# Gathers of expert outputs for the second layer: plain copies summed by VectorE for six token tiles, and a new order of weight preparation, roots and projections

**Trace summary.** One profiled execution on the slowest core, in us unless ns is written; L12 is line 12 of the kernel. 1 busy time (PEld: TensorE's weight loads), 2 busy tenths in 40 slices (PEclk: granted clock), 3 DMA queues, 4 the chain that ended last, 5 costly groups with the idle time before them and its releaser, 6 DMA issues.

```text
span 1509.5 us, 30358 instructions
## 1 busy us (share of the span) xinstructions
PE 1294.1 (86%) x10660; PEld 829.6 (55%) x10674; DVE 896.4 (59%) x1865; ACT 629.5 (42%) x1066; POOL 308.6 (20%) x336
## 2 busy tenths in 40 slices
PE   6878899999999999986759999999972868768997
PEld 3446677777777877764424444444531656424443
DVE  5776455555565555668653555544332665578886
ACT  3445344444444444442314444444431333236664
POOL 2443000000000000000012233333267853010000
PEclk9997999999999999996779999999995869789999
DMA  5111343524435352422315767865268520000000
GB/s 181 68 66 43 100 178 138 200 105 174 142 127 204 135 185 109 156 85 89 124 70 178 257 227 257 303 242 170 98 125 133 85 43 3 2 1 8 21 21 32
DMA packets 44238, 184.26 MB, mean 122 GB/s; under 512 B 8688, under 2 KB 9200, under 8 KB 36368
## 3 DMA queue, kind: packets, MB, share of 16 engines
q0 software_dynamic: 21280, 95.41, 20.3%
q1 hardware_dynamic: 19440, 75.41, 14.3%
q10 hardware_dynamic: 3456, 12.58, 2.3%
HBM read 135.65 MB, written 47.73 MB: 121 GB/s over the span
## 4 chain that ended last, share of the span: by engine, by line
PE 55%; DVE 18%; issue 13%; POOL 7%; ACT 4%; DMA 2%; DVEq 1%; ACTq 0%; POOLq 0%; SPq 0%
PE ps L929 14%; PE ps L931 13%; PE ps L930 13%; POOL h L506 3%; PE ps L1036 3%; PE ps L1019 3%; PE ps L1255 2%; DVE ff L1976 2%; DVE amf L1983 1%; PE ps L1120 1%; PE ps L1052 1%; POOL rt_out L466 1%; PE ps L1348 1%; PE ps L1366 1%; POOL qraw L539 1%
## 5 line engine op out<-in xcount | busy, mean ns | idle before, releaser
L929 PE MATMUL ps<-nT_hi,wa_hi 128*128 128x368 f16 x448 | 147.9, 330 | 11.8 <-DVE wa_lo L1395 8.1
L930 PE MATMUL ps<-nT_lo,wa_hi 128*128 128x368 f16 x448 | 147.3, 329 | 0.0
L931 PE MATMUL ps<-nT_hi,wa_lo 128*128 128x368 f16 x448 | 147.0, 328 | 0.1
L496 POOL DMA_INDIRECT xg<-xrow,idx x61 | 61.4, 1007 | 276.7 <-PE ps L1120 121.5
L1559 DVE TENSOR_TENSOR a<-sq,E 92x368 f32<-92x368 f32 x64 | 31.7, 534 | 136.3 <-ACT sq L694 136.3
L1731 DVE SCALAR_TENSOR_TENSOR nrm<-ps,xg,nrm 128x256 f32<-128x256 f32 x61 | 29.5, 484 | 133.3 <-ACT nrm L737 112.1
L930 PE MATMUL ps<-wa_lo,nT_hi 128*92 128x128 f16 (+1 forms) x560 | 107.1, 235 | 0.0
L929 PE MATMUL ps<-wa_hi,nT_hi 128*92 128x128 f16 (+1 forms) x560 | 107.1, 235 | 0.0
L931 PE MATMUL ps<-wa_hi,nT_lo 128*92 128x128 f16 (+1 forms) x560 | 107.1, 235 | 0.0
L929 PE MATMUL ps<-wide,xT 128*128 x244 | 93.6, 383 | 12.9 <-issue 8.2
L491 POOL DMA_DIRECT2D wsp<-we_sp x16 | 8.6, 539 | 446.6 <-DVE we_sp L1395 446.6
(11 more groups left out here) (302 smaller groups left out, 3326.1 us busy)
## 6 DMA issues: line engine op xcount, KB each, us to landing
we_st<-in_we POOLq DMA_DIRECT2D x16, 1536.0 KB, 6.8
wsp<-we_sp POOLq DMA_DIRECT2D x16, 1536.0 KB, 5.4
wide<-wsp SPq DMA_DIRECT2D x16, 1536.0 KB
yslot<-yt POOLq DMA_DIRECT2D x61, 256.0 KB
wq_st<-in_ffq SPq DMA_DIRECT2D x24, 512.0 KB, 6.0
wq_st<-in_ffq ACTq DMA_DIRECT2D x24, 512.0 KB
wide<-in_wa SPq DMA_DIRECT2D x10, 1024.0 KB, 4.8
xt<-in_x SPq DMA_DIRECT2D x12, 512.0 KB, 3.5
```

The costliest lines, as they stand in the source:

```text
L496: pool.indirect_dma_start(Q["xg"][:, g % 4, :].bitcast(U32), None, xrow, bass.IndirectOffsetOnAxis(ap=idx[:, g:g + 1], axis=0)).then_inc(x ...
L929: nc.tensor.matmul(dst, lhs[0], rhs[0], start=start, stop=False)
L930: nc.tensor.matmul(dst, lhs[0], rhs[1], start=False, stop=False)
L931: return nc.tensor.matmul(dst, lhs[1], rhs[0], start=False, stop=stop)
```

**Old kernel.**

| what | before |
|---|---|
| median of 3 runs | 1509.93 us (1509.91 to 1511.84) |
| the profiled execution's own time, and its span | 1511.43 us, 1509.5 us |
| mean granted TensorE clock | 0.922 |
| busy: PE, VectorE, ScalarE, GpSimd | 1294.1, 896.4, 629.5, 308.6 us |
| the 48 adding gathers on GpSimd (line 506) | 80.8 us, 1684 ns each |
| 1120 to 1160 us: PE busy, GpSimd busy | 4.45 us, 34.05 us |
| 1180 to 1240 us: PE busy, VectorE busy, GpSimd busy | 42.98, 34.81, 40.58 us |
| granted clock, 1140 to 1160 us and 1220 to 1240 us | 0.50 and 0.55 |

**Reference program.**

```python
# mixture: top 4 of 16 experts per token, plus a shared expert
combine = zeros((T, E)).at[arange(T)[:, None], topk_idx].set(topk_w)
def step(acc, ws):
    wg, wu, wd, cw = ws
    return acc + cw[:, None] * _swiglu_ffn(x, wg, wu, wd), None
routed, _ = lax.scan(step, zeros_like(x), (w_gate, w_up, w_down, combine.T))
shared = _swiglu_ffn(x, sw_gate, sw_up, sw_down)
h = h + routed + shared
# second layer's attention: 16 heads of 32, 4 key and value heads
n = _layernorm(h)
Q, K, V = n @ Wq, n @ Wk, n @ Wv            # split into heads
Q = Q * cos + rotate_half(Q) * sin
K = K * cos + rotate_half(K) * sin
A = softmax(where(causal, Q @ K.T / sqrt(32), -inf))
h = h + (A @ V) @ Wo
```

**Change tried.** For token tiles 0 to 5 the 24 adding gathers become plain ones (`collect`) that land in spare buffers, four rows for each token; VectorE sums them and adds them to h (`returned`: two sums of pairs, and two additions into h). Four of the six landing buffers are distinct, and tiles 4 and 5 use the first two again once VectorE has taken the earlier rows out. VectorE's additions and layer norm statistics of tiles 0 to 2 stand between the last shared tiles, with the deviations of the first group, its shift, and tile 3 there too. Tiles 6 to 11 keep the adding gathers, in another order among the roots and cosine products. The two halves of the second layer's projection weights (unit_a, unit_b) are prepared with other work between them. The output weights are converted ahead of chunk 0's later projections on ScalarE, and split on VectorE behind the mask and softmax steps of chunk 0. Each chunk now turns the next group's rows behind its scores (chunk 0: ahead of them) and then starts the next chunk's projections.

```diff
@@ -207,6 +207,9 @@
         PT = big[:].rearrange("p a b -> p (a b)")[:, 2 * G4 * CW:2 * G4 * CW + 2048].rearrange("p (w g x) -> p w g x", w=4, g=G4)
         flat = big[:].rearrange("p a b -> p (a b)")
         xn = flat.rearrange("p (k d) -> p k d", d=D)
+        landing = [flat[:, 2048 * x:2048 * x + 2048].rearrange("p (j d) -> p j d", d=D) for x in range(3)]
+        landing += [wq_st[:].rearrange("p a b -> p (a b)")[:, 0:2048].rearrange("p (j d) -> p j d", d=D), landing[0], landing[1]]
         fT = nT[0][:].rearrange("p a b -> p (a b)")[:, 0:2 * FF].bitcast(BF16).rearrange("p (x a b) -> p x a b", x=2, b=P)
         qi = nT[1][:].rearrange("p a b -> p (a b)").bitcast(BF16).rearrange("p (k d) -> p k d", d=D)
         og, sgl = [st_a[:, x * 1024:(x + 1) * 1024].rearrange("p (a b) -> p a b", a=2) for x in range(2)]
@@ -499,10 +502,16 @@
             def keep(g):
                 pool.dma_start(yslot[g * P:(g + 1) * P, :], Q["yt"][:, g % 4, :]).then_inc(y_out[g % 2], 16)
+            def collect(k):
+                if k > 3:
+                    pool.wait_ge(c_h, ready(NT + k - 4))
+                for j in range(TOPK):
+                    pool.indirect_dma_start(landing[k][:, j, :], None, yslot,
+                                            bass.IndirectOffsetOnAxis(ap=slot[:, k, j:j + 1], axis=0)).then_inc(sh_in[k], 16)
             def share(k, j):
-                if j or k >= 6:
-                    pool.wait_ge(sh_in[k % 6], SHARES[k % 6] + 64 * (k // 6) + 16 * j)
+                pool.wait_ge(sh_in[k % 6], SHARES[k % 6] + 64 + 16 * j)
                 pool.indirect_dma_start(h[:, k, :], None, yslot, bass.IndirectOffsetOnAxis(ap=slot[:, k, j:j + 1], axis=0),
                                         compute_op=ALU.add).then_inc(sh_in[k % 6], 16)
@@ -537,38 +546,44 @@
             def cosine(c, j):
                 pool.wait_ge(f_sh, 5 * c + j + 1)
                 nc.gpsimd.tensor_tensor(Fm["qraw"][:, j, :], Fm["qraw"][:, j, :], cosT[:], ALU.mult).then_inc(f_cos, 1)
-                if c and j < 4:
+                if c and j < 3:
                     nc.gpsimd.tensor_tensor(Fm["qs"][:, j, :], Fm["qs"][:, j, :], sinT[:], ALU.mult).then_inc(f_cos, 1)
-            for j in range(TOPK):
-                shares(0, j)
-                shares(1, j)
+            for k in range(5):
+                collect(k)
+            turned_root(0)
+            collect(5)
             pool.wait_ge(m_y, VT)
             shares(2, 0)
-            turned_root(0)
+            cosine(0, 0)
+            cosine(0, 1)
             nc.gpsimd.memset(Fm["qp"][:, :, :, SL:], 0.0).then_inc(f_pad, 1)
-            shares(3, 0)
             turned_root(1)
-            cosine(0, 0)
-            shares(2, 1)
-            cosine(0, 1)
             cosine(0, 2)
-            shares(2, 2)
             cosine(0, 3)
             cosine(0, 4)
-            shares(2, 3)
+            shares(2, 1)
             pool.wait_ge(wa_lo, UNITS + 1)
             nc.gpsimd.memset(st_a[:], 0.0).then_inc(f_pad, 1)
+            shares(2, 2)
+            cosine(1, 0)
+            cosine(1, 1)
+            shares(2, 3)
+            for j in range(2, 5):
+                cosine(1, j)
+            turned_root(2)
+            shares(3, 0)
             shares(3, 1)
+            cosine(2, 0)
+            cosine(2, 1)
+            shares(3, 2)
+            cosine(2, 2)
+            shares(3, 3)
+            cosine(2, 3)
+            cosine(2, 4)
+            turned_root(3)
             for j in range(5):
-                cosine(1, j)
-            shares(3, 2)
-            turned_root(2)
-            shares(3, 3)
-            turned_root(3)
-            for c in range(2, CH):
-                for j in range(5):
-                    cosine(c, j)
+                cosine(3, j)
             pipeline(pool, NT, [(0, lambda k, p, half: root(rf_ask, k, rt_in[:, p:p + 1], rt_out[:, p:p + 1], rf_done))])
             for n, x in enumerate((slice(0, EARLY), slice(EARLY, NT))):
                 root(rq_ask, n, rq_in[:, x], rq_out[:, x], rq_done)
@@ -770,7 +785,6 @@
                 if v < VT:
                     gate(v, v % 2)
             unit_a_hi(UNITS - 1, m_gu, VT)
-            unit_b_hi(UNITS - 1, m_dn, VT)
             def moved(c, j):
@@ -815,48 +829,34 @@
             high(0)
             normed(2)
             high(1)
+            unit_b_hi(UNITS - 1, m_dn, VT)
             high(2)
             moved(0, 0)
             moved(0, 1)
+            act.wait_ge(wa_in, 16 * (UNITS + 1))
+            nc.scalar.activation(wo[0][:].rearrange("p a b -> p (a b)"), st_a[:], ACT.Copy, scale=WS).then_inc(wa_hi, 1)
             for c in range(CH):
                 k = GT * (c + 1)
-                if c % 2 == 0:
+                for j in range(2, 6):
+                    moved(c, j)
+                if c:
+                    weights_turned(c - 1)
+                if c + 1 < CH:
                     normed(k)
                     normed(k + 1)
-                moved(c, 2)
-                if c % 2 == 0:
-                    high(k)
-                    normed(k + 2)
-                moved(c, 3)
-                if c % 2 == 0:
-                    high(k + 1)
-                moved(c, 4)
-                if c % 2 == 0:
-                    high(k + 2)
-                moved(c, 5)
-                if c == 0:
-                    act.wait_ge(wa_in, 16 * (UNITS + 1))
-                    nc.scalar.activation(wo[0][:].rearrange("p a b -> p (a b)"), st_a[:], ACT.Copy, scale=WS).then_inc(wa_hi, 1)
-                else:
-                    weights_turned(c - 1)
-                if c == 1:
-                    normed(k)
-                    normed(k + 1)
+                if c:
                     exponential(c)
                     y_high(c - 1)
+                if c + 1 < CH:
                     high(k)
                     normed(k + 2)
                     high(k + 1)
                     high(k + 2)
                     moved(c + 1, 0)
+                if c == 0:
+                    exponential(c)
+                if c + 1 < CH:
                     moved(c + 1, 1)
-                else:
-                    if c + 1 < CH:
-                        moved(c + 1, 0)
-                        moved(c + 1, 1)
-                    exponential(c)
-                    if c:
-                        y_high(c - 1)
             weights_turned(CH - 1)
             y_high(CH - 1)
@@ -1258,7 +1258,7 @@
             def turn(c):
                 pe.wait_ge(f_s, c + 1)
-                pe.wait_ge(ln_lo, ready(2 * NT + min(NT, GT * (c + (3 if c % 2 else 2))) - 1))
+                pe.wait_ge(ln_lo, ready(2 * NT + min(NT, GT * (c + 2)) - 1))
                 for w in range(4):
                     pe.wait_ge(f_pe, free(4 * c + w))
                     for g in range(G4):
@@ -1290,30 +1290,25 @@
             for k in range(GT):
                 row_turn_l1(k)
             pe.wait_ge(wa_lo, UNITS)
-            pe.wait_ge(wb_lo, UNITS)
             project(0, 0)
             project(0, 1)
+            pe.wait_ge(wb_lo, UNITS)
             for c in range(CH):
                 k = GT * (c + 1)
                 for j in range(2, 6):
                     project(c, j)
-                    if c % 2 == 0 and j < 5:
-                        row_turn_l1(k + j - 2)
                 if c:
                     turn(c - 1)
+                    scores(c)
+                    weighted(c - 1)
+                if c + 1 < CH:
+                    for j in range(GT):
+                        row_turn_l1(k + j)
                 if c == 0:
+                    scores(c)
+                if c + 1 < CH:
                     project(c + 1, 0)
                     project(c + 1, 1)
-                scores(c)
-                if c == 1:
-                    weighted(c - 1)
-                    for j in range(GT):
-                        row_turn_l1(k + j)
-                if 0 < c < CH - 1:
-                    project(c + 1, 0)
-                    project(c + 1, 1)
-                if c > 1:
-                    weighted(c - 1)
             turn(CH - 1)
             weighted(CH - 1)
@@ -1793,9 +1788,21 @@
             dve.sem_inc(t_done, 1)
             with dve.Fori(12, LOOPS) as i:
                 tiles(i, False)
+            def returned(k):
+                y = landing[k]
+                dve.wait_ge(sh_in[k], SHARES[k] + 64)
+                dve.sem_inc(passed, 1)
+                V.tensor_tensor(y[:, 0, :], y[:, 0, :], y[:, 1, :], ALU.add)
+                order(V.tensor_tensor(y[:, 2, :], y[:, 2, :], y[:, 3, :], ALU.add))
+                order(V.tensor_tensor(row(k), row(k), y[:, 0, :], ALU.add))
+                V.tensor_tensor(row(k), row(k), y[:, 2, :], ALU.add).then_inc(c_h, 1)
             def total_stats(k):
-                dve.wait_ge(sh_in[k % 6], SHARES[k % 6] + 64 * (k // 6 + 1))
+                if k < 6:
+                    dve.wait_ge(c_h, ready(NT + k))
+                else:
```

(58 more changed lines are left out.)

**Outcome.** The kernel now needs 0.92% more time.

| | before | changed |
|---|---|---|
| median of 4 runs | 1510.66 us (1509.91 to 1511.84) | 1524.99 us (1523.36 to 1525.21) |
| ratio, with its 95% interval | 1 | 1.0092 (1.0074 to 1.0109) |
| the profiled execution's time, and its span | 1511.43 us, 1509.5 us | 1525.21 us, 1523.3 us |
| mean granted TensorE clock | 0.922 | 0.919 |
| busy: PE, VectorE, ScalarE, GpSimd | 1294.1, 896.4, 629.5, 308.6 us | 1307.1, 919.6, 629.9, 289.5 us |

The change made the kernel 14 us slower, 0.9%. Of the 13.8 us between the two spans, 13.2 are there when the attention ends. The first gather is issued 1.8 us later than before (1106.18 instead of 1104.36), which need not be the change's doing: in the six kernels measured with the same plain gathers it comes between 1103.7 and 1106.4. The other 11.4 us arose between that gather and the end of the attention.

A forecast was written before the change was run, and what follows sets the result against it. The prediction took GpSimd's queue to bound the kernel where the change acts. Its terms, -28 + 10 + 5 - 3, sum to -16 us, giving 1494 us with a range of 1480 to 1505 us.

The forecast's parts named there:

- Step 1: GpSimd's queue ahead of the first root: with plain gathers the root comes at about 1128 instead of 1156, 28 us sooner.
- Step 2: Start of the attention: chunk 0's scores should start near 1158 instead of 1186.75 us, following the sooner root.
- Step 3: GpSimd behind the first root: gathers cost about 10 us, the memset's wait 5; chunk 1's scores at about 1198, not 1213.50.
- Step 4: Attention chunks 1 to 3: no further loss counted; chunk 3's scores at about 1264 instead of 1280.80, despite its late rows.
- Step 5: PE's matmuls: a shorter pause should spare some of those at half clock, perhaps 3 us.
- What follows the attention: The kernel's part behind the attention: claimed unchanged, with no term in the sum.
- The rival: Chunks 1 to 3: gathers delay GpSimd's cosine products, PE halves clock, 28 us and 4 more lost: 1514 us; slower 0.04.

**Why the forecast of 1494 us was wrong.**

The kernel was forecast 16 us faster and became 14 us slower.

**The main cause.** The new order of the work among the attention's chunks costs more than the plain gathers win. With that order alone, and all 48 gathers adding as before, the kernel took 1536.8 us against 1511.4. With the plain gathers and VectorE's additions, and the chunks' order as before, it took 1505.6. The two differences, +25.4 and -5.8 us, sum to +19.6; together the halves cost 14.3, as the sooner root is felt at chunk 0's scores for the most part only with the new order (its maxima come 4.4 and 2.5 us sooner with one half, 13.6 with both). Three parts of the order were priced one at a time in the changed kernel (1525.0 us):

- VectorE's split of the output weights stood behind chunk 0's scores and maxima. GpSimd's memset, and behind it all its gathers and cosine products, waited 13.1 us for it. With the split ahead of the scores: 1517.9 us, so 7.1 us.
- The 12 adding gathers of tiles 9 to 11 stood ahead of and among chunk 2's cosine products, which its scores need. With them left out, so that h lacks what they bring: 1513.6 us, so 11.4 us, and 10.6 us of that between the maxima of chunks 1 and 2.
- The last three tiles' rows were normed and turned behind chunk 2's scores, and chunk 3's projections behind them. With these rows beside chunk 2's projections, two projections of chunk 3 right behind its scores, and for this all 12 gathers ahead of chunk 2's cosine products: 1516.1 us, so 8.9 us, of which 6.4 between the maxima of chunks 2 and 3.

Between the maxima of chunks 0 and 3 these came to 8.9, 10.6 and 6.4 us, 25.8 of the 26.4 us that the changed kernel has over the one before (119.05 and 92.67 us). With its part taken out, each of the three steps is within 2.2 us of the kernel before's (29.0, 35.2 and 29.0 us, against 26.9, 37.4 and 28.5). They were taken out one at a time and not together, so that nothing else adds to the loss is argued from this sum and not measured. By the ratios to the kernel before, which was measured anew beside each (1.0092 changed, then 1.0036, 1.0025, 1.0029), the three prices are 8.5, 10.1 and 9.5 us of 1511, each uncertain by some 3 to 4 us (an estimate from the intervals of the two ratios).

**Step 1: the first reciprocal root of the layer norm comes 28 us sooner.** Direction right, size wrong: 1139.45 instead of 1155.79, thus 16.3 us. The price of a plain gather was nearly right (1.26 us with its wait, 1.15 forecast), and the 20 ahead of the root were issued by 1131.6 us. The miss is that the root was timed by the gathers alone. It also needs VectorE, which stood 9.30 us among the last token tiles of the shared expert behind ScalarE, and ScalarE had stopped for 7.08 us. With VectorE's additions moved out of the shared tiles (that kernel took 1532.1 us) ScalarE still stood 7.18 us, so it isn't VectorE's waiting that stops it. The forecast called delays there free, because PE was idle behind these tiles. They were not, as the third tile's additions and the root stand in VectorE's order behind them: that tile's gathers were issued by 1121.3 us, and VectorE began to sum them only at 1135.1, where the forecast had all three tiles summed by about 1125.

**Step 2: chunk 0's scores start near 1158.** They started at 1173.2, 15 us late, 11 of it from the root; from the root to the scores it took 33.7 us, where the forecast had 30.

**Step 3: about 15 us are given back on GpSimd up to chunk 1** (seven more gathers behind the first root, and a memset that waits for a split). From chunk 0's scores to chunk 1's the forecast had 40 us and the trace has 37.8. The wait for the split was foreseen, and its size was about right (5 us forecast; 7.1 measured, with the split ahead of chunk 0's scores).

**Step 4: from chunk 1 to chunk 3 nothing more is lost.** This is the step that failed most, and it turned the sign. The forecast had 66 us between these scores (1198 to 1264), about the 67.3 us of the kernel before. It is 83.2 us. The forecast named the late rows of the last group and the gathers between cosine products, and put both at nothing beyond chunk 1. The measured prices are 10.6 us for the 12 gathers of the last three tiles (chunk 1 to chunk 2) and 6.4 us for the late rows (chunk 2 to chunk 3). The diff and the trace of the kernel before allowed a price: six adding gathers at 1.85 us are 11 us on the path wherever a cosine product behind them is what the scores wait for. In the kernel before, the last six adding gathers (1211 to 1223 us) are not on the chain that ended last, and GpSimd waited for VectorE right behind them:

```profile
1221.86 1.55 POOL L506 DMA_INDIRECT h<-yslot,slot  x1 [0.30 <-issue]
1235.33 0.87 POOL L466 TENSOR_TENSOR rt_out<-rt_in,neg_half 128x3 f32<-128x3 f32 x1 [11.92 <-DVE rt_in L1407]
```

**Step 5: 3 us from a shorter pause at half clock.** Not seen: the mean granted clock went from 0.922 to 0.919. From 1120 to 1160 us PE was busy for 26.0 us instead of 4.45, yet at a mean granted clock of 0.72. Behind the row turns of chunks 1 and 2 the projections ran at 1.2 GHz for 3 to 5 us (0.31 us from one matmul of 368 columns to the next at 1231 to 1235 us, 0.155 at full clock from 1235 on). Chunk 2's scores, behind a wait of 7.61 us, took 7.08 us at 1.2 GHz, where the kernel before, with PE busy up to them, took 5.03.

**What follows the attention** was forecast unchanged, and it was: 207.3 us from the rows behind the attention to the end, 206.8 before.

**The rival.** The forecast's strongest way to a slower kernel (1514 us; slower was given a chance of 0.04) had a part of the right mechanism, gathers that keep GpSimd behind on the cosine products of chunks 1 to 3. The late rows of the last group were not in it. It was 11 us too small and far too unlikely.

**Left open.** Why ScalarE stands among the shared tiles, and what that costs in the whole time. It stands there in all six kernels measured with plain gathers (longest idle time 6.6 to 10.7 us, before an activation that no trace row releases) and in neither of the two with only adding ones (none above 4 us). The records of instruction packets do not tell: one is seen from 1111 to 1113 us in the kernel before and one from 1113 to 1115 us in the changed one, and none at its halt from 1118 to 1125 us. The Trainium skill ("Runtime: NRT & Kernel Launch", Instruction fetch mechanics) says that each engine's sequencer fetches its own instructions in blocks through a DMA queue, mostly hidden; no run here shows whether such a fetch was behind the halt.

**What to carry to other kernels.**

An order of program is a queue: when costly issues (here 1.85 us each) are moved within it, price every product behind them, chunk by chunk to the end of the stage, and not only the first one that the change frees. If two independent edits come in one change, forecast each by itself; here the gathers alone were worth -6 us and the order alone +25 us. Then ask what each does to the other: here chunk 0 gained 9 us more from the plain gathers and the order together than from the gathers alone. A memset or a copy that waits for another engine belongs where the thing it waits for is long done, since everything behind it in its queue waits too.

**What the runs showed of the hardware.**

- A plain indirect gather of 128 rows of 2 KB kept GpSimd for 0.95 us, an adding one for 1.55 us, both with 0.30 us until the next. In stretches where GpSimd's queue moved all of the data, plain ones moved 203 GB/s at a DMA busy share of 0.69 (1120 to 1130 us, changed kernel, eight issued), and adding ones 138 GB/s at 0.89 (1140 to 1160 us, before, eleven issued).
- VectorE's product of two SBUF tensors of 128x368 took 0.54 us with no product of GpSimd beside it. Beside products of GpSimd of the same kind the same instruction took 0.58 to 5.10 us in the changed kernel: 0.58 us at 1166.20 and 1167.42, beside a group of three, and 5.10 us at 1194.79, beside four in a row (VectorE's timeline):

```profile
1193.60 0.54 DVE L1847 TENSOR_TENSOR qs<-qs,sinT 128x368 f32<-128x368 f32 x1
...
1194.79 5.10 DVE L1847 TENSOR_TENSOR qs<-qs,sinT 128x368 f32<-128x368 f32 x1
```

The Trainium skill ("GPSIMD Engine Reference", Specifications) says that GpSimd shares its SBUF interfaces with VectorE and that they contend when a VectorE instruction has two SBUF inputs. By that rule, the trace agrees where the product took 5.10 us instead of 0.54, though two others beside GpSimd's products lost only 0.04 us. It was off the path here, as VectorE then waited 8.90 us for GpSimd's last cosine product anyway.
